# Query units of two attentions: split before the turn, and turned by a crossbar DMA instead of TensorE

## The chip, the cores and the metric

The kernel runs on one core of a Trainium2 chip. The metric is the device time of one execution in microseconds. A profile is of one execution; its times count from the start of its span.

## The reference

Four gated pairs of attention and feed-forward over x (2 batches of 256 tokens, width 512) and a context of 2 x 512 tokens. The first and the last attention are the large ones, with 32 query heads and 8 key and value heads of width 128. Cut to what matters:

```python
# first attention (weights L0), on q of the normed x, k and v of the context
q = _apply_rope((query @ wq).reshape(...), 0)
k = _apply_rope((key @ wk).reshape(...), 0)
raw = jnp.einsum('bhqd,bhkd->bhqk', q, k) / scale
attn = jax.nn.softmax(raw + mask, axis=-1)
out = jnp.einsum('bhqk,bhkd->bhqd', attn, v) ... @ wo
# last attention (weights L3), k and v of context and x together
q = rms_norm(q, q_norm_w)      # over the 128 of a head, times a weight per column
k = rms_norm(k, k_norm_w)
scores = jnp.einsum('bhgqd,bhkd->bhgqk', qg, k) * (1 / sqrt(128))
```

All of it is f32. The result is x plus the gated output of each of the eight stages in turn.

## The kernel before

An f32 product is made of three f16 ones: each operand is split into a high f16 half and a low one (the rest), and `three` (L632 to L634) multiplies high by high, high by low and low by high. ScalarE writes most high halves, VectorE or GpSimd the low ones.

The first attention is called A0, the last A3. Both run the same code with different parameters. `pe_project`, `act_project`, `dve_project` and `pool_project` make keys and values of all tokens and then the first four query units. A query unit is the product of 128 tokens with the query weights of one group of four heads (512 columns), token-major in one PSUM bank. Its path before the change:

- A0: VectorE rotates it (rope, L1539 and L1543) into `work[0]` and `work[1]`, GpSimd adds the two (L1409) in `work[0]`. A3: ScalarE squares it (L1102, which writes the squares into `work[1]`), GpSimd makes the root (L1363, L1365), VectorE scales it (L1548) into `work[0]`.
- TensorE turns it, with four f32 transposes of 128x128 (L680 for the first four units, L785 later), into bank BANK_T.
- ScalarE writes the high half of the turned unit, scaled by `qcol[:, 0:1]`, from PSUM to `m.Q[0]` (L1160, L1196), VectorE the low half to `m.Q[1]` (L1610).

Then comes the attention proper, 8 bodies. A body i handles key head i: 16 tiles (4 groups g of 128 query tokens, by 4 heads h), and in the first seven bodies it also makes the four query units of the next head. Every engine runs the same list of slots: 20 per body, 16 for tiles and 4 for units. In A0 the units are slots 7, 11, 15, 19, in A3 slots 7, 12, 16, 19. At slot n of a body the engines work on the items of slot n and of slots before it:

- TensorE: scores of the tile of slot n, or the product of the unit of slot n; then the transposes of the unit of slot n-4; then value and output steps of a group: steps 1 to 3 are the value products (L831), 4 and 5 the output products (L846, L852). Step s of a group comes s slots after the group is closed, and it is closed four slots after its last tile. Groups close at slots 7, 12, 17 and 22, so step 1 is at slots 8, 13, 18 and 3 of the next body, step 4 at slots 11, 16, 1 and 6.
- VectorE: search of the peak of the tile of slot n (L1664 in A0, L1667 in A3) or, in A0, the rotation of the unit; for slot n-1 the reciprocal (L1676), in A3 the scaling of a unit; for slot n-2 the low half of the probabilities (L1683); for slot n-4 the low half of a unit (L1610); low half of the group's output at step 3 (L1700), addition to X at step 5 (L1713).
- ScalarE: for slot n-4 the high half of a unit (L1196), at step 3 the high half of the output (L1201), the exponential of the tile of slot n (L1213) or, in A3, the squares of a unit, and the high half of one piece of the next weights (L1172, L1179).
- GpSimd: its part of a unit; for slot n-1 the high half of the probabilities (L1432, L1437); in slots 1 to 4 and 11 to 14 the low half of a piece of the next weights (L1359).
- SyncE: for slot n-2 one DMA transpose of a tile of probabilities (L552), which value step 1 of its group waits for (`landed`), and two weight loads per body (L539 at slot 6, L542 at slot 16).

Each engine takes its list in order. In A0 scores have a ring of four banks, in A3 of two.

Of the kernel before, what the change touches and what calls it, by code (L numbers as in the profile page):

```python
# [93 lines left out]
class ProjectSems:  # L94


    def __init__(self, sem, name):
# [18 lines left out]
        self.un_tp = sem(name + "_un_tp")  # L116
# [52 lines left out]
def build(nc, T, out):  # L169
    root = ExitStack()  # L170
    with root:
# [32 lines left out]
        work = [xn[:, 0:2, :], xn[:, 2:4, :]]  # L204
        xT = R.pair("xT", [P, NC, NT * P])
# [50 lines left out]
        def attention_memory(a):  # L256
# [29 lines left out]
            m.Q, m.O = late.pair("Q", [P, HG, NT * P]), late.pair("O", [P, HG, P])  # L286
# [245 lines left out]

        def turn_probabilities(sp, a, m, s, w, last_loads):


            def slot(i, n, first, units, tail):
# [9 lines left out]
                if prev and prev[1] == "tile":  # L546
                    j, _, k = prev
                    g, h = divmod(k, HG)
                    sp.wait_ge(s.probs_lo, 16 * j + k + 1)
                    if h == 0 and 4 * j + g >= 2:  # L550
                        sp.wait_ge(s.valued, 4 * j + g - 1)
                    sp.dma_start_transpose(  # L552
                        m.PT[:, g % 2, :, :, h * P:(h + 1) * P].rearrange("p x c k -> p (x c) k"),
                        m.split[:, h].rearrange("p x k -> p (x k)")).then_inc(landed[h], 16)

            for i in range(a.bodies):
# [108 lines left out]
        def pe_project(pe, a, m):  # L665
# [61 lines left out]
            unit_ready = s.un_tok if a is A0 else s.un_pre  # L727
            pe.wait_ge(s.kv_pre, 2 * tiles)
            pe.wait_ge(s.kv_lo, 4 * tiles)
            for u in range(NT + 2):  # L730
                if u < NT:
                    product(u, tok_cols(xT, u), m.wq, 0).then_inc(s.un_mm, 1)
                v = u - 2
                if v >= 0:
                    pe.wait_ge(unit_ready, v + 1)
                    if v >= 2:
                        pe.wait_ge(s.un_lo, v - 1)
                    turn(BANK_T + v % 2, work[0], v % 2).then_inc(s.un_tp, 1)
# [7 lines left out]
        def pe_attention(pe, a, m, s, V, score):  # L746
            reader = s.peaked if a is A0 else s.exped
            unit_ready = None if m is None else (m.s.un_tok if a is A0 else m.s.un_pre)

            def slot(i, n, first, units, tail):  # L750
                item = None if tail else a.back(i, n, units, tail)
                if item:
                    _, kind, k = item
                    if kind == "unit":
                        if first and k == 0:
                            pe.wait_ge(m.s.un_lo, NT)
# [6 lines left out]
                    if kind == "tile":  # L763
                        if m is not None and k % HG == 0:
                            pe.wait_ge(m.s.un_hi, NT * i + k // HG + 1)
                            pe.wait_ge(m.s.un_lo, NT * i + k // HG + 1)
# [12 lines left out]
                if prev and a is not A2:  # L779
                    j, kind, k = prev  # L780
                    if kind == "unit":
                        pe.wait_ge(m.s.un_lo, NT * (j + 1) + k)
                        pe.wait_ge(unit_ready, NT * (j + 1) + k + 1)
                        for h in range(HG):
                            last = pe.transpose(PS[:, BANK_T, h * P:(h + 1) * P],  # L785
                                                work[0][:, k % 2, h * P:(h + 1) * P], ident)
                        last.then_inc(m.s.un_tp, 1)
                elif prev:
# [330 lines left out]
        def act_project(act, a, m):  # L1119
# [34 lines left out]
            for u in range(NT + 1):  # L1154
                if u < NT and a is A3:
                    act.wait_ge(s.un_mm, u + 1)
                    act_squares(act, u, u % 2, s.un_sq)
                if u:
                    act.wait_ge(s.un_tp, u)
                    act.activation(m.Q[0][:, :, (u - 1) * P:u * P], heads(PS[:, BANK_T + (u - 1) % 2, :]),  # L1160
                                   ACT.Identity, scale=qcol[:, 0:1]).then_inc(s.un_hi, 1)
# [19 lines left out]
        def act_attention(act, a, m, s, PT, scale):  # L1181
            def slot(i, n, first, units, tail):
                prev = None if (first and n < a.lag) or (tail and n >= a.lag) else a.back(i, n - a.lag, units, tail)
                if prev:
# [9 lines left out]
                    elif kind == "unit":  # L1194
                        act.wait_ge(m.s.un_tp, NT * (j + 1) + k + 1)
                        act.activation(m.Q[0][:, :, k * P:(k + 1) * P], heads(PS[:, BANK_T, :]),  # L1196
                                       ACT.Identity, scale=qcol[:, 0:1]).then_inc(m.s.un_hi, 1)
# [17 lines left out]
                elif item and a is A3:  # L1215
                    act.wait_ge(m.s.un_mm, NT * (i + 1) + item[2] + 1)
                    act_squares(act, BANK_U, item[2] % 2, m.s.un_sq)
# [341 lines left out]
        def dve_project(dve, a, m):  # L1559
# [34 lines left out]
            for u in range(NT + 1):  # L1594
                if u < NT:
                    dve_unit(dve, a, m, u, u, u)
                if u:
                    dve_unit_lo(dve, m, u - 1, u - 1, BANK_T + (u - 1) % 2)
# [42 lines left out]
        def dve_attention(dve, a, m, s, PT, gcol):  # L1641
            def slot(i, n, first, units, tail):
# [26 lines left out]
                elif item and a is A0:  # L1669
                    dve_unit(dve, a, m, NT * (i + 1) + item[2], item[2], BANK_U)  # L1670
# [16 lines left out]
                if prev:  # L1687
# [7 lines left out]
                    elif kind == "unit":  # L1695
                        dve_unit_lo(dve, m, NT * (j + 1) + k, k, BANK_T)
# [264 lines left out]
        def _(dve):  # L1961

            dve.memset(qcol[:, 0:1], -float(P) ** -0.5).then_inc(const_ready, 1)
            dve.memset(qcol[:, 1:2], 1.0).then_inc(const_ready, 1)
# [27 lines left out]
            dve.tensor_scalar(qcol[:, 0:1], qcol[:, 0:1], float(P) ** -0.5, None, ALU.mult).then_inc(norm_ready, 1)  # L1992
# [42 lines left out]
```

## Time and profile before

| | |
|---|---|
| median of 3 runs | 1540.36 us (1536.14 to 1540.69) |
| profiled execution, its own time | 1538.64 us |
| its span, first to last instruction | 1536.8 us |
| mean granted TensorE clock | 0.943 |
| TensorE, VectorE, ScalarE, GpSimd busy | 1333.6, 1110.8, 694.7, 729.8 us |
| first score of A0, of A3 | 157.2 us, 1028.2 us |
| bodies | 45.55 us in A0, 55.0 us in A3 |

Busy time is time in which an engine has an instruction under way; issuing DMAs and waiting are not in it. Matmuls overlap, so the duration of one is longer than its distance from the next.

### The profile page before, as it was taken

How to read it: one execution, taken by the hardware profiler on the slowest of the kernel's cores; microseconds unless marked ns; L12 is line 12 of the kernel's file. 1: busy time of each engine (PE TensorE's matmuls, PEld its weight loads, DVE VectorE, ACT ScalarE, POOL GpSimd, SP SyncE). 2: the span in 40 equal slices, each digit the busy share in tenths (PEclk: the TensorE clock that was granted, in tenths of full speed). 3: DMA queues.
4: the chain of work that ended last, by engine and by line, in shares of the span. 5: the costliest groups of instructions: out<-in, count | busy, mean ns of one | idle time of the engine just before them, and what ended most of it. 6: DMA issues, size and time to landing. Idle time of an engine off the chain costs nothing.

```text
span 1536.8 us, 24226 instructions
## 1 busy us (share of the span) xinstructions
PE 1333.6 (87%) x7178; PEld 685.2 (45%) x7178; DVE 1110.8 (72%) x2138; ACT 694.7 (45%) x1695; POOL 729.8 (47%) x967
## 2 busy tenths in 40 slices
PE   4889799999999656678777998979999999999968
PEld 2444344444444223435555444534445445445444
DVE  4544788888989686768889533348888888888755
ACT  3221444544544231546657544445555555555321
POOL 2232667767766430024433333137666665766500
PEclk9999899999999876879989999999999999999989
DMA  6010576666575521400002000008868767776840
GB/s 240 22 50 6 96 151 128 133 150 144 122 150 110 110 65 47 173 1 2 1 1 110 28 28 28 0 1 167 162 135 172 150 134 166 147 163 136 155 74 28
DMA packets 380014, 149.31 MB, mean 97 GB/s; under 512 B 352121, under 2 KB 353785, under 8 KB 379442
## 3 DMA queue, kind: packets, MB, share of 16 engines
q1 hardware_dynamic: 378466, 147.96, 43.5%
q10 hardware_dynamic: 1488, 0.59, 0.1%
q8 instruction: 32, 0.52, 0.1%
q14 instruction: 28, 0.23, 0.1%
HBM read 63.58 MB, written 1.05 MB: 42 GB/s over the span
## 4 chain that ended last, share of the span: by engine, by line
PE 60%; DVE 19%; issue 9%; ACT 5%; POOL 4%; DMA 2%; DVEq 0%; ACTq 0%; POOLq 0%
PE PS L632 12%; PE PS L634 12%; PE PS L633 12%; PE PS L831 9%; PE PS L846 6%; DVE arena L1683 3%; DVE arena L1667 3%; PE PS L852 2%; PE PS L649 2%; POOL arena L1359 1%; PE PS L680 1%; DVE arena L1692 1%; POOL arena L1437 1%; DMA arena<-arena 1%; PE PS L785 1%
## 5 line engine op out<-in xcount | busy, mean ns | idle before, releaser
L632 PE MATMUL PS<-arena 128*128 128x512 f16 (+6 forms) x1164 | 433.4, 374 | 53.0 <-DVE arena L1823 16.0
L633 PE MATMUL PS<-arena 128*128 128x512 f16 (+6 forms) x1164 | 433.3, 374 | 0.0
L634 PE MATMUL PS<-arena 128*128 128x512 f16 (+6 forms) x1164 | 433.2, 374 | 0.0
L1683 DVE SCALAR_TENSOR_TENSOR arena<-arena 128x512 f16<-128x512 f32 (+1 forms) x256 | 284.3, 1110 | 21.9 <-POOL arena L1437 19.9
L1432 POOL TENSOR_TENSOR arena<-arena 128x1 f32<-128x1 f32 x320 | 136.9, 428 | 249.3 <-DVE arena L1676 246.9
L1213 ACT ACTIVATE arena<-PS,arena 128x768 f32<-128x768 f32 (+1 forms) x192 | 159.3, 829 | 194.5 <-DVE arena L1667 123.7
L831 PE MATMUL PS<-arena 128*128 128x512 f16 x960 | 237.1, 379 | 7.2 <-DMA arena<-arena 6.0
L1359 POOL TENSOR_TENSOR arena<-arena 128x512 f16<-128x512 f32 (+2 forms) x144 | 184.6, 1293 | 77.7 <-ACT arena L1117 42.2
L1437 POOL TENSOR_SCALAR arena<-arena 128x512 f16<-128x512 f32 (+1 forms) x256 | 207.6, 811 | 0.1
L632 PEld LDWEIGHTS PS<-arena 128*128 128x128 f16 (+3 forms) x1164 | 116.7, 100 | 191.9 <-issue 54.4
L1667 DVE TENSOR_REDUCE arena<-PS 128x1 f32<-128x768 f32 (+1 forms) x192 | 165.3, 861 | 44.9 <-PE PS L634 44.5
L634 PEld LDWEIGHTS PS<-arena 128*128 128x128 f16 (+3 forms) x1164 | 116.7, 100 | 128.1 <-issue 14.0
L633 PEld LDWEIGHTS PS<-arena 128*128 128x128 f16 (+3 forms) x1164 | 116.4, 100 | 124.0 <-issue 12.3
L1213 ACT ACTIVATE arena<-arena 128x512 f32<-128x512 f32 x128 | 92.1, 720 | 155.7 <-DVE arena L1664 155.5
L831 PEld LDWEIGHTS PS<-arena 128*128 (+1 forms) x960 | 93.3, 98 | 100.6 <-issue 13.1
L846 PE MATMUL PS<-arena 128*128 (+1 forms) x512 | 122.9, 383 | 16.2 <-ACT arena L1201 14.8
L1548 DVE TENSOR_TENSOR arena<-PS,arena 128x512 f32<-128x512 f32 x56 | 38.4, 687 | 76.5 <-POOL arena L1365 76.5
L1664 DVE CUSTOM_DVE_ANT_0 arena<-PS,arena 128x512 f32<-128x512 f32 x128 | 87.5, 684 | 2.4 <-issue 1.7
L1102 ACT ACTIVATE arena<-PS 128x128 f32<-128x128 f32 x224 | 58.9, 279 | 65.1 <-PE PS L634 56.0
L1363 POOL TENSOR_TENSOR arena<-arena 128x4 f32<-128x4 f32 x56 | 11.4, 204 | 153.4 <-ACT arena L1102 153.4
L846 PEld LDWEIGHTS PS<-arena 128*128 128x128 f16 x512 | 48.5, 98 | 77.4 <-ACT arena L1201 22.9
L1409 POOL TENSOR_TENSOR arena<-arena 128x512 f32<-128x512 f32 x32 | 54.1, 1690 | 55.5 <-DVE arena L1543 55.5
(200 smaller groups left out, 1834.8 us busy)
## 6 DMA issues: line engine op xcount, KB each, us to landing
arena<-x_wq SPq DMA_DIRECT2D x16, 1024.0 KB, 5.9
arena<-x_wo SPq DMA_DIRECT2D x16, 1024.0 KB, 6.3
arena<-ctx SPq DMA_DIRECT2D x2, 2048.0 KB, 10.2
arena<-x_wk SPq DMA_DIRECT2D x2, 2048.0 KB, 12.2
arena<-x_wv SPq DMA_DIRECT2D x2, 2048.0 KB, 17.1
arena<-arena SPq DMA_TRANSPOSE x256, 3.7
arena<-f_up SPq DMA_DIRECT2D x1, 4096.0 KB, 14.0
arena<-f_down SPq DMA_DIRECT2D x1, 4096.0 KB, 24.5
```

Of the source, the lines that this page charges most:

```text
L632: pe.matmul(ps, lh, rh, start=first, stop=False)
L633: pe.matmul(ps, lh, rl, start=False, stop=False)
L634: return pe.matmul(ps, ll, rh, start=False, stop=last)
L831: last = pe.matmul(PS[:, BANK_O, :], m.V[step == 2][:, tile_of(b, c), bass.ds(j * P, P)], PT[step == 3][:, c, :], start=step == 1 and c == ...
L846: pe.matmul(PS[:, BANK_Y, :], m.O[0][:, h, :], m.wo[x][:, par + h, :], start=h + x == 0, stop=False)
L1213: act.activation(dst, src, ACT.Exp, bias=peak[:, k % 4:k % 4 + 1], scale=scale, accum_out=total[:, k % 4:k % 4 + 1]).then_inc(s.exped, 1)
L1359: return pool.tensor_tensor(dst, src, hi, ALU.subtract)
L1432: pool.tensor_tensor(tinyp[:, col], inv[:, col], inv[:, col], ALU.add)
L1437: pool.tensor_scalar(m.split[:, h, 0, :], s.prob[:, prob_ring(a, k), :], inv[:, k % 4:k % 4 + 1], 1.0, ALU.mult, ALU.mult).then_inc(s.prob ...
L1664: dve.tensor_tensor_reduce(s.prob[:, k % 4, :], PS[:, bank, :], negmask[:, k // HG, :], 1.0, BIG, ALU.add, ALU.min, peak[:, k % 4:k % 4 + ...
L1667: dve.tensor_reduce(peak[:, k % 4:k % 4 + 1], PSflat[:, bank * 512:bank * 512 + a.keys], AX.X, ALU.max, negate=True).then_inc(s.peaked, 1)
L1683: dve.scalar_tensor_tensor(out=m.split[:, k % 4, 1, :], in0=s.prob[:, prob_ring(a, k), :], scalar=inv[:, k % 4:k % 4 + 1], in1=m.split[:, ...
```

## The change

The unit is split while it is still token-major, and both halves are turned together by one DMA.

- ScalarE (`act_unit_hi`) writes the high half and VectorE (`dve_unit_lo`, now a subtraction) the low half, from `work[0]` in SBUF to `halves[u % 2]`, one contiguous row of 2 x 512 f16 per token. This buffer is the space of `work[1][:, u % 2]`. Both do so in slot n for the unit of slot n-3 (before: n-4).
- SyncE (`turn_unit`) issues one DMA transpose of the 128 x 1024 f16 for the unit of slot n-4, behind the probability tile of that slot. For it the two Q halves become one tensor `m.Qs`. TensorE's transposes and the semaphore `un_tp` are gone.
- Scores wait for `un_landed`. Since the buffer is shared, the rotation of a unit (A0, VectorE) and the squares of a unit (A3, ScalarE) wait until the turn of the unit two before it has landed. This holds for the first four units too.
- The column by which a query was scaled is gone: the keys are scaled by the product of both (`qcol[:, 1:2]`), in A0 by minus the root of 1/128.

```diff
+        halves = [work[1][:, r, :].bitcast(F16).rearrange("p (x n) -> p x n", x=2) for r in range(2)]
...
+            m.Qs = late.take("Q", [P, 2, HG, NT * P], F16)
+            m.Q, m.O = [m.Qs[:, x] for x in range(2)], late.pair("O", [P, HG, P])
...
+        def turn_unit(sp, m, U, u):
+
+            sp.wait_ge(m.s.un_lo, U + 1)
+            sp.dma_start_transpose(m.Qs[:, :, :, u * P:(u + 1) * P].rearrange("p x h k -> p (x h) k"),
+                                   halves[u % 2].rearrange("p x n -> p (x n)")).then_inc(m.s.un_landed[u % 2], 16)
+
+        def unit_landed(eng, m, U):
+
+            eng.wait_ge(m.s.un_landed[U % 2], 16 * (U // 2 + 1))
...
+                prev = None if (first and n < 4) or tail else a.back(i, n - 4, units, tail)
+                if prev and prev[1] == "unit":
+                    turn_unit(sp, m, NT * (prev[0] + 1) + prev[2], prev[2])
+
+            for u in range(NT):
+                turn_unit(sp, m, u, u)
...
-            for u in range(NT + 2):
-                if u < NT:
-                    product(u, tok_cols(xT, u), m.wq, 0).then_inc(s.un_mm, 1)
-                v = u - 2
-                if v >= 0:
-                    pe.wait_ge(unit_ready, v + 1)
-                    if v >= 2:
-                        pe.wait_ge(s.un_lo, v - 1)
-                    turn(BANK_T + v % 2, work[0], v % 2).then_inc(s.un_tp, 1)
+            for u in range(NT):
+                product(u, tok_cols(xT, u), m.wq, 0).then_inc(s.un_mm, 1)
...
-                            pe.wait_ge(m.s.un_hi, NT * i + k // HG + 1)
-                            pe.wait_ge(m.s.un_lo, NT * i + k // HG + 1)
+                            pe.wait_ge(m.s.un_landed[k // HG % 2], 32 * i + 16 * (k // HG // 2 + 1))
...
-                if prev and a is not A2:
-                    j, kind, k = prev
-                    if kind == "unit":
-                        pe.wait_ge(m.s.un_lo, NT * (j + 1) + k)
-                        pe.wait_ge(unit_ready, NT * (j + 1) + k + 1)
-                        for h in range(HG):
-                            last = pe.transpose(PS[:, BANK_T, h * P:(h + 1) * P],
-                                                work[0][:, k % 2, h * P:(h + 1) * P], ident)
-                        last.then_inc(m.s.un_tp, 1)
...
                 if u < NT and a is A3:
                     act.wait_ge(s.un_mm, u + 1)
+                    if u >= 2:
+                        unit_landed(act, m, u - 2)
                     act_squares(act, u, u % 2, s.un_sq)
                 if u:
-                    act.wait_ge(s.un_tp, u)
-                    act.activation(m.Q[0][:, :, (u - 1) * P:u * P], heads(PS[:, BANK_T + (u - 1) % 2, :]),
-                                   ACT.Identity, scale=qcol[:, 0:1]).then_inc(s.un_hi, 1)
+                    act_unit_hi(act, a, m, u - 1, u - 1)
+
+        def act_unit_hi(act, a, m, U, u):
+            act.wait_ge(m.s.un_tok if a is A0 else m.s.un_pre, U + 1)
+            act.activation(halves[u % 2][:, 0, :], work[0][:, u % 2, :], ACT.Copy).then_inc(m.s.un_hi, 1)
...
+                    act.wait_ge(m.s.un_landed[item[2] % 2], 32 * (i + 1) + 16 * (item[2] // 2))
                     act_squares(act, BANK_U, item[2] % 2, m.s.un_sq)
...
                 if u < NT:
+                    if u >= 2 and a is A0:
+                        unit_landed(dve, m, u - 2)
                     dve_unit(dve, a, m, u, u, u)
                 if u:
-                    dve_unit_lo(dve, m, u - 1, u - 1, BANK_T + (u - 1) % 2)
+                    dve_unit_lo(dve, m, u - 1, u - 1)
...
-        def dve_unit_lo(dve, m, U, u, bank):
+        def dve_unit_lo(dve, m, U, u):
             dve.wait_ge(m.s.un_hi, U + 1)
-            dve.scalar_tensor_tensor(out=m.Q[1][:, :, u * P:(u + 1) * P], in0=heads(PS[:, bank, :]),
-                                     scalar=qcol[:, 0:1], in1=m.Q[0][:, :, u * P:(u + 1) * P], op0=ALU.mult,
-                                     op1=ALU.subtract).then_inc(m.s.un_lo, 1)
+            dve.tensor_tensor(halves[u % 2][:, 1, :], work[0][:, u % 2, :], halves[u % 2][:, 0, :], ALU.subtract)\
+                .then_inc(m.s.un_lo, 1)
...
+                    dve.wait_ge(m.s.un_landed[item[2] % 2], 32 * (i + 1) + 16 * (item[2] // 2))
                     dve_unit(dve, a, m, NT * (i + 1) + item[2], item[2], BANK_U)
...
-                    elif kind == "unit":
-                        dve_unit_lo(dve, m, NT * (j + 1) + k, k, BANK_T)
+                prev = None if (first and n < 3) or tail else a.back(i, n - 3, units, tail)
+                if prev and prev[1] == "unit":
+                    dve_unit_lo(dve, m, NT * (prev[0] + 1) + prev[2], prev[2])
...
-            dve.memset(qcol[:, 0:1], -float(P) ** -0.5).then_inc(const_ready, 1)
-            dve.memset(qcol[:, 1:2], 1.0).then_inc(const_ready, 1)
+            dve.memset(qcol[:, 1:2], -float(P) ** -0.5).then_inc(const_ready, 2)
...
-            dve.tensor_scalar(qcol[:, 0:1], qcol[:, 0:1], float(P) ** -0.5, None, ALU.mult).then_inc(norm_ready, 1)
+            dve.tensor_scalar(qcol[:, 1:2], qcol[:, 1:2], qcol[:, 0:1], float(P) ** -0.5, ALU.mult, ALU.mult)\
+                .then_inc(norm_ready, 1)
```

## Rows read from the trace of the kernel before

**Rows 1.** Windows: two bodies of A0, two of A3 (header line first).
```profile
core 0: us, PE busy (x) PEld busy (x) DVE busy (x) ACT busy (x) POOL busy (x), PEclk, DMA share, GB/s
288.50:334.05 45.55, 43.91 (x210) 20.51 (x209) 40.16 (x105) 21.75 (x48) 33.26 (x44) 1.00 0.64 139
334.05:379.60 45.55, 43.89 (x210) 20.47 (x208) 40.12 (x105) 21.75 (x48) 33.27 (x44) 1.00 0.66 138
...
1194.60:1249.60 55.00, 54.11 (x280) 27.43 (x280) 45.49 (x65) 29.13 (x81) 36.96 (x48) 1.00 0.74 153
```

**Rows 2.** Timeline of TensorE in A0: start, length, instruction, idle before and releaser.
```profile
334.74 1.03 PE L831 MATMUL PS<-arena 128*128 128x512 f16 x4 [0.21 <-issue]
```

**Rows 3.** Timelines of GpSimd and VectorE in A0.
```profile
327.18 1.16 POOL L1359 TENSOR_TENSOR arena<-arena 128x512 f32 x1
...
327.25 1.64 DVE L1683 SCALAR_TENSOR_TENSOR arena<-arena 128x512 f16<-128x512 f32 x1
...
330.14 1.13 DVE L1683 SCALAR_TENSOR_TENSOR arena<-arena 128x512 f16<-128x512 f32 x1
...
338.41 0.69 DVE L1539 TENSOR_TENSOR arena<-PS,arena 128x512 f32<-128x512 f32 x1 [1.72 <-PE PS L634]
```

**Rows 4.** The line of the DMA transposes, 328 to 332 us; then 1178 to 1186.
```profile
L552 SPq DMA_TRANSPOSE arena<-arena x2: 1232/1232/1233, 328.9 to 331.3; - x2
...
DMA to landing us min/median/max: 3.1/3.1/3.1
...
DMA to landing us min/median/max: 3.7/5.2/6.7
```

**Rows 5.** Timelines of TensorE and GpSimd in A3.
```profile
1151.59 0.39 PE L632 MATMUL PS<-arena 128*128 x1 [0.42 <-ACT arena L1213]
...
1142.75 1.16 POOL L1359 TENSOR_TENSOR arena<-arena 128x512 f16<-128x512 f32 x1
...
1145.62 1.15 POOL L1359 TENSOR_TENSOR arena<-arena 128x512 f16<-128x512 f32 x1
```

**Rows 6.** Timeline of VectorE in A3, slots 17 and 0.
```profile
1183.90 0.96 DVE L1667 TENSOR_REDUCE arena<-PS 128x1 f32<-128x768 f32 x1 [1.01 <-PE PS L634]
...
1191.89 0.96 DVE L1667 TENSOR_REDUCE arena<-PS 128x1 f32<-128x768 f32 x1 [1.69 <-PE PS L634]
```

**Rows 7.** Chain that ended last, in A0: start, length, what.
```profile
338.37 0.44 PE PS L785 x4
```

**Rows 8.** Single lines: duration in ns, min/median/max (L1683 from 200 to 460 us).
```profile
L1172 ACT ACTIVATE arena<-arena x56: 612/617/628, 160.3 to 1368.8; 128x512 f16<-128x512 f32 x56
...
L1610 DVE SCALAR_TENSOR_TENSOR arena<-PS,arena x64: 737/744/752, 150.3 to 1421.9; 128x512 f16<-128x512 f32 x64
...
L1556 DVE TENSOR_TENSOR arena<-arena x8: 1217/1218/1226, 23.2 to 851.7; 128x1024 f16<-128x1024 f32 x8
...
L1683 DVE SCALAR_TENSOR_TENSOR arena<-arena x93: 726/752/1640, 199.5 to 459.9; 128x512 f16<-128x512 f32 x93
```

**Rows 9.** Timeline of VectorE in A0, slots 10 to 12.
```profile
317.56 0.16 DVE L1676 RECIPROCAL arena<-arena 128x1 f32<-128x1 f32 x1 [0.19 <-ACT arena L1213]
...
319.24 0.69 DVE L1539 TENSOR_TENSOR arena<-PS,arena 128x512 f32<-128x512 f32 x1 [0.15 <-PE PS L634]
...
323.29 1.64 DVE L1683 SCALAR_TENSOR_TENSOR arena<-arena 128x512 f16<-128x512 f32 x1 [0.54 <-POOL arena L1437]
```

**Rows 10.** Timeline ahead of the bodies of A0.
```profile
146.55 0.69 DVE L1539 TENSOR_TENSOR arena<-PS,arena 128x512 f32<-128x512 f32 x1 [1.24 <-PE PS L634]
...
147.98 1.27 POOL L1409 TENSOR_TENSOR arena<-arena 128x512 f32<-128x512 f32 x1 [1.32 <-DVE arena L1543]
...
158.82 0.69 DVE L1664 CUSTOM_DVE_ANT_0 arena<-PS,arena 128x512 f32<-128x512 f32 x1
```

**Rows 11.** Timeline ahead of the bodies of A3.
```profile
1017.60 0.28 ACT L1102 ACTIVATE arena<-PS 128x128 f32<-128x128 f32 x1 [1.45 <-PE PS L634]
...
1018.82 0.20 POOL L1363 TENSOR_TENSOR arena<-arena 128x4 f32<-128x4 f32 x1 [1.30 <-ACT arena L1102]
...
1020.13 0.69 DVE L1548 TENSOR_TENSOR arena<-PS,arena 128x512 f32<-128x512 f32 x1 [1.90 <-POOL arena L1365]
...
1028.19 0.63 PE L632 MATMUL PS<-arena 128*128 128x512 f16 x1
```

More of the change, by code:

```diff
@@ L115, in __init__ @@
         self.un_tok = sem(name + "_un_tok")
-        self.un_tp = sem(name + "_un_tp")
+        self.un_landed = [sem(name + "_un_landed%d" % p) for p in range(2)]
         self.un_hi = sem(name + "_un_hi")
@@ L285, in attention_memory @@
                 late = Region(common_end)
-            m.Q, m.O = late.pair("Q", [P, HG, NT * P]), late.pair("O", [P, HG, P])
+            m.Qs = late.take("Q", [P, 2, HG, NT * P], F16)
+            m.Q, m.O = [m.Qs[:, x] for x in range(2)], late.pair("O", [P, HG, P])
             if a is A3:
@@ L726, in pe_project @@
             pe.wait_ge(s.cv_lo, 4)
-            unit_ready = s.un_tok if a is A0 else s.un_pre
             pe.wait_ge(s.kv_pre, 2 * tiles)
             pe.wait_ge(s.kv_lo, 4 * tiles)
-            for u in range(NT + 2):
-                if u < NT:
-                    product(u, tok_cols(xT, u), m.wq, 0).then_inc(s.un_mm, 1)
-                v = u - 2
-                if v >= 0:
-                    pe.wait_ge(unit_ready, v + 1)
-                    if v >= 2:
-                        pe.wait_ge(s.un_lo, v - 1)
-                    turn(BANK_T + v % 2, work[0], v % 2).then_inc(s.un_tp, 1)
+            for u in range(NT):
+                product(u, tok_cols(xT, u), m.wq, 0).then_inc(s.un_mm, 1)
         def scores_bank(a, k):
@@ L747, in pe_attention @@
             reader = s.peaked if a is A0 else s.exped
-            unit_ready = None if m is None else (m.s.un_tok if a is A0 else m.s.un_pre)
             def slot(i, n, first, units, tail):
@@ L754, in slot @@
                     if kind == "unit":
-                        if first and k == 0:
-                            pe.wait_ge(m.s.un_lo, NT)
                         pe.wait_ge(m.s.un_pre, NT * (i + 1) + k)
@@ L778, in slot @@
                     prev = None
-                if prev and a is not A2:
-                    j, kind, k = prev
-                    if kind == "unit":
-                        pe.wait_ge(m.s.un_lo, NT * (j + 1) + k)
-                        pe.wait_ge(unit_ready, NT * (j + 1) + k + 1)
-                        for h in range(HG):
-                            last = pe.transpose(PS[:, BANK_T, h * P:(h + 1) * P],
-                                                work[0][:, k % 2, h * P:(h + 1) * P], ident)
-                        last.then_inc(m.s.un_tp, 1)
-                elif prev:
+                if prev and a is A2:
                     j, _, k = prev
@@ L1193, in slot @@
                                        ACT.Copy).then_inc(s.probs_hi, 1)
-                    elif kind == "unit":
-                        act.wait_ge(m.s.un_tp, NT * (j + 1) + k + 1)
-                        act.activation(m.Q[0][:, :, k * P:(k + 1) * P], heads(PS[:, BANK_T, :]),
-                                       ACT.Identity, scale=qcol[:, 0:1]).then_inc(m.s.un_hi, 1)
+                prev = None if (first and n < 3) or tail else a.back(i, n - 3, units, tail)
+                if prev and prev[1] == "unit":
+                    act_unit_hi(act, a, m, NT * (prev[0] + 1) + prev[2], prev[2])
                 for j, g, step in a.group_steps(i, n, first, tail):
@@ L1694, in slot @@
                                           PT[0][:, g % 2, :, h * P:(h + 1) * P], ALU.subtract).then_inc(s.probs_lo, 1)
-                    elif kind == "unit":
-                        dve_unit_lo(dve, m, NT * (j + 1) + k, k, BANK_T)
+                prev = None if (first and n < 3) or tail else a.back(i, n - 3, units, tail)
+                if prev and prev[1] == "unit":
+                    dve_unit_lo(dve, m, NT * (prev[0] + 1) + prev[2], prev[2])
                 for j, g, step in a.group_steps(i, n, first, tail):
```

## The prediction, made before the changed kernel was run

> **What bounds the kernel now.** I read the page first, then the windows of one repetition of each big attention, then each engine's timeline through it, and the chain last. Averages over the span mix stages with other limits, so the windows count. A repetition ("body") of the first attention lasts 45.55 us with TensorE busy 43.9, VectorE 40.2 and GpSimd 33.3; one of the last attention 55.0 us with 54.1, 45.5 and 37.0 [rows 1]. TensorE is nearly full in both. The question is what its few waits hang on, since a saving ahead of such a wait is lost.
>
> TensorE's timeline shows them, the same in every body. In the first attention there are two for ScalarE's output split (slots 6 and 1) and one of 0.21 us at slot 18 [rows 2]. Slot 18 is value step 1 (L831), which needs the probability tile of slot 13 landed. VectorE wrote that tile's low half at 330.14 for 1.13 us [rows 3], SyncE issued its turn at 331.3, and there a turn lands 3.1 us after its issue [rows 4]: 334.4 and the hand-over. So slot 18 hangs on VectorE and the DMA already, with TensorE 0.2 us ahead. At slot 19 it is VectorE that waits, 1.72 us at 338.41, for TensorE [rows 3]: from slot 18 to slot 2 TensorE sets the pace. In the last attention TensorE waits twice for an exponential, at slots 5 and 6 (0.42 us) [rows 5], behind a stretch in which VectorE and GpSimd hand each other probability tiles; elsewhere VectorE waits for TensorE (1.01 us at 1183.90) [rows 6].
>
> **What is removed.** Four f32 transposes per unit, 0.44 us on the chain [rows 7]. There are 28 units in the bodies of each attention and 4 ahead of each. If TensorE kept all of it in the bodies, 56 x 0.44 = 24.6 us would go. The splits move from PSUM to SBUF: ScalarE's to a shape that L1172 has, 0.62 us; VectorE's from 0.74 us (L1610) to an operation with two SBUF inputs. No row has that at 512 columns; with 1024 it takes 1.22 us (L1556) [rows 8], so between 0.61 and 0.74, of which I take 0.68. What changes is place and company. ScalarE no longer waits for the transposes, which is worth nothing where nobody waits for it. The key scale takes the other column: same instructions on the same operands, zero.
>
> **Company.** L1683, also with two SBUF inputs, takes 0.73 us alone and up to 1.64 [rows 8]. At 327.25 it starts 0.07 us behind a GpSimd subtraction of 1.16 us and ends 0.55 us after it [rows 3]: it waited the subtraction out. L1610, which reads PSUM, stays within 0.737 to 0.752 us in 64 cases. So a low split on SBUF takes between 0.68 and 0.68 + 1.1 us, and holds up GpSimd's next operation by up to 0.68.
>
> The Trainium skill ("SBUF — State Buffer", section "Who interferes with whom") states this as an exclusive lock on a port pair, taken by a VectorE instruction with two SBUF inputs against a GpSimd instruction that reads SBUF. Without such a lock the sum below would lose 0.6 us in each body of both attentions and 0.5 us at the start, and come to +1.4 us instead of +10.3; the trace sides with the lock.
>
> **First attention, per body.** Units sit at slots 7, 11, 15, 19. TensorE turned them at 11, 15, 19 and 3; VectorE's low splits move from there to 10, 14, 18 and 2.
> - Slot 19: the transposes lie in the stretch that TensorE paces: -0.44.
> - Slots 11 and 15: TensorE reaches slot 18 0.88 us earlier and waits there; the landing decides. VectorE splits unit 0 now before the rotation of unit 1 (slot 11) instead of behind it. There it has 0.19 + 0.15 us of idle [rows 9], so the rotation starts some 0.5 us later (0.68, plus 0.15 for GpSimd's operation in hand, less 0.34), and with it GpSimd's addition and the next probability tile. Unit 1 is now split in slot 14, ahead of the tile of slot 13, behind which it used to run: 0.8 us more, the same 0.68 and 0.15. Together +1.3 us on the landing, bounds 0 (it all fits in idle) and 1.9 (each split waits out a subtraction).
> - Slot 3: this saving, and the split now at slot 2, lie in VectorE's stretch ahead of the wait at slot 6; the number of its operations before the search of slot 4 stays: 0, at worst +0.5.
>
> Net +0.86, and over the seven bodies that make units +6.0.
>
> **Last attention, per body.** Units sit at slots 7, 12, 16, 19. The transposes of slots 11, 16 and 0 lie where VectorE waits for TensorE, and the low splits at 10, 15 and 19 have idle about them (1.01 and 1.69 us [rows 6]): 3 x 0.44 = -1.3. The split at slot 15 runs behind the tile of slot 13 here. The transposes of slot 3 lie in VectorE's stretch and give nothing. In it a slot takes 2.87 us, the distance of GpSimd's subtractions, 1142.75 and 1145.62 [rows 5]. The low split now falls in slot 2, beside the residual addition, and as GpSimd is full there, 0.6 us of it reach the exponential for which slot 6 waits: +0.6 (bounds 0 and 1.2). Net -0.7, seven times: -4.9.
>
> **Ahead of the bodies.** Before, four units went through two banks on TensorE. Now a unit's halves lie in two buffers, so the third unit waits for the landing of the first, the fourth for that of the second: two landings of 3.1 us stand in a row. First attention: the second rotation starts at 146.55, and 1.43 us later GpSimd's addition of 1.27 [rows 10], so it takes 1.36. 146.55 + 1.36 + 0.68 (split) + 3.1 + 1.36 + 0.68 + 3.1 + 1.36 = 158.2; addition 1.27, high split 0.62 and low split 0.68 make 160.8, and 0.5 for an addition and a split in each other's way 161.3, when the first search can start. It started at 158.82 [rows 10]: +2.5. Last attention: the squares take 1.22 us, the root on GpSimd 1.31, and the second scaling (0.69) starts at 1020.13 [rows 11]. 1020.13 + 0.69 + 0.68 + 3.1 = 1024.6; + (1.22 + 1.31 + 0.69 + 0.68 + 3.1) = 1031.6; + 1.22 + 1.31 + 0.69 = 1034.8 for the first score, which stood at 1028.19: +6.7. Both: +9.2, bounds +6 (another 1 to 2 us hidden by what else holds the first slots) and +12 (a landing of 3.7 [rows 4], four in a row, 2.4 more).
>
> **DMA.** Four turns more per body beside sixteen. The DMA engines are busy 0.64 to 0.66 of a first-attention body and 0.74 of a last-attention one [rows 1]; at a quarter more turns that is about 0.8 and 0.9 at most. An issue holds SyncE 1.23 us [rows 4], in slots of over 2 us on average. A unit's turn is issued behind the probability tile of its own slot, and its scores come eight slots later or more. The nearest deadline is the last attention's slot 19, whose squares write the buffer that slot 16 turns, right behind a weight load, where a landing took 6.7 us [rows 4]; ScalarE may wait 1 to 2 us, ahead of a VectorE idle of 1.69. I take nothing. Without that cover it is 1 us per body, 7 us.
>
> **Sum.** 2.5 + 6.7 + 6.0 - 4.9 = +10.3 us. The profiled execution took 1538.6 us around its span of 1536.8, and the median of the runs is 1540.4; the sum gives 1549 from the one, 1551 from the other. I say 1550.0 (+0.6%). The forecast's own range is 1544 to 1558.
>
> **Rivals.**
> - TensorE keeps its saving: 24.6 us less the 9.2 of the starts, 1525. For it: 96 to 98% busy, and VectorE's 5 us of idle per body. Against: slot 18 waits already, so the landing there would have to come 0.9 us earlier, not later. The milder form, in which the last attention keeps all 1.75 us and the first its 0.44, is 1540.4 + 9.2 - 12.3 - 3.1 = 1534. It decides from the point where VectorE's idle takes up all of the displaced splits. Chance 0.17.
> - The displaced splits fit in ahead of slot 18 (0 instead of +1.3) and the rest is as forecast: 10.3 - 9.1 = +1.2, 1541.6. For it: another idle of 0.54 us, behind GpSimd, in that stretch [rows 9]. Against: that idle moves along with GpSimd's addition. Chance 0.2.
> - The turns crowd the DMA engines. If value step 1 waits 1 us more in one group of each of 14 bodies, +14 on top: 1564; in more groups, more. For it: the 6.7 us behind a load. Against: the average share and the order of issue. Chance 0.11.
> - The forecast: 0.52.
>
> A time within 0.3% (4.6 us) of 1540.4 can't be told from no change. The first rival is faster, the second the same, the others slower but for the forecast's edge: faster 0.17, same 0.24, slower 0.59. The range reaches from the milder form of the first rival to the mild one of the third: 1533 to 1564.
>
> **What would show it.** L785 gone; the last attention's first score 6.7 us later behind its products; bodies of 46.4 and 54.3 us for 45.55 and 55.0; at slot 18 TensorE idle about 2.4 us until a DMA; low splits of 0.68 us, stretched where GpSimd subtracts. Bodies of 44 and 53.3 us would prove me wrong on the displaced splits, waits of value step 1 at slots 8 or 13 on the DMA, and starts under 5 us late on the two landings.

## The result and the profile after

The changed kernel takes 1559.9 us in the median (1557.9 to 1562.1, four runs), the kernel before 1538.3 beside it (1535.9 to 1540.7, four runs): ratio 1.0132, 95% interval 1.011 to 1.0153, so 1.3% slower. The forecast said 1550.0, slower by 9.6 us than the 1540.4 it started from; the two medians are 21.7 us apart (19.6 from 1540.4). The profiled execution spans 1556.1 us against 1536.8, 19.3 more, and those are what can be placed in the program. "After" is the changed kernel; its line numbers differ a little (L826 is value steps 1 to 3, L841 and L847 output steps 4 and 5, L1611 the low split of a unit, L1684 that of a tile, L1408 and L1436 GpSimd's addition and high part of a tile).

| where | forecast | after less before |
|---|---|---|
| context load and rotation ahead of A0's start | 0 | -1.2 |
| start of A0 (four units, up to the first search) | +2.5 | +2.3 |
| seven A0 bodies | +6.0 | 7 x 1.27 = +8.9 |
| between the attentions | 0 | -1.7 |
| start of A3 (up to the first score) | +6.7 | +6.7 |
| A3 bodies with units | -4.9 | +0.5 in the first, 0.0 in the others |
| last body of A3 | 0 | +3.6 |

The sum of the right column is 19.1. The rows ahead of A0 and between the attentions hold nothing of the change; I take them for what two executions differ by (the first rotation of A0 starts at 142.78, 143.96 and 144.48 us in the traces of after, before and e1).

Windows of one A0 body, one A3 body and a stretch of A3's last body, after (columns as in [rows 1]):
```profile
348.80:395.60 46.80, 42.62 (x192) 18.40 (x193) 40.37 (x104) 20.85 (x49) 35.01 (x45) 1.00 0.75 157
1100.05:1155.23 55.18, 52.88 (x264) 25.47 (x265) 46.27 (x65) 28.54 (x81) 38.34 (x48) 1.00 0.89 172
1430.00:1450.00 20.00, 16.96 (x86) 8.04 (x84) 16.98 (x27) 8.76 (x18) 11.76 (x14) 0.98 1.00 211
```
Against [rows 1] TensorE is busy 1.2 to 1.3 us less a body (four transposes are 1.76 us on the chain), and the body is no shorter. GpSimd is busy 1.4 to 1.8 us longer with about as many instructions: it is being held. The DMA share went from 0.66 to 0.75 and from 0.74 to 0.89.

TensorE's waits in one A0 body, after (slot 1, 3, 6, 7, 17, 18 and 1 again):
```profile
348.80 1.90 PE L841 MATMUL PS<-arena 128*128 x8 [0.50 <-ACT arena L1199]
...
353.46 1.02 PE L826 MATMUL PS<-arena 128*128 128x512 f16 x4 [0.61 <-DMA arena<-arena]
...
358.95 1.25 PE L841 MATMUL PS<-arena 128*128 x5 [0.80 <-ACT arena L1199]
...
361.31 0.38 PE L649 MATMUL PS<-arena 128*128 128x512 f16 x1 [0.46 <-POOL arena L1358]
...
385.57 1.04 PE L847 MATMUL PS<-arena 128*128 x4 [0.49 <-DVE arena L1702]
...
388.46 1.03 PE L826 MATMUL PS<-arena 128*128 128x512 f16 x4 [1.21 <-DMA arena<-arena]
...
395.61 0.60 PE L841 MATMUL PS<-arena 128*128 x2 [0.50 <-ACT arena L1199]
```
The period is 395.61 - 348.80 = 46.81. Slot 18 waits for the DMA, 1.21 us where [rows 2] have 0.21. New are slots 3, 7 and 17.

VectorE and GpSimd in that body, after, about the low splits of slots 2 and 10:
```profile
352.48 1.63 DVE L1684 SCALAR_TENSOR_TENSOR arena<-arena 128x512 f16<-128x512 f32 x1
354.04 0.68 DVE L1611 TENSOR_TENSOR arena<-arena 128x512 f16<-128x512 f32 x1
...
371.24 0.68 DVE L1611 TENSOR_TENSOR arena<-arena 128x512 f16<-128x512 f32 x1
...
376.48 1.64 DVE L1684 SCALAR_TENSOR_TENSOR arena<-arena 128x512 f16<-128x512 f32 x1 [1.32 <-POOL arena L1436]
```
```profile
354.14 1.13 POOL L1436 TENSOR_SCALAR arena<-arena 128x512 f16<-128x512 f32 x1
...
356.98 0.69 POOL L1436 TENSOR_SCALAR arena<-arena 128x512 f16<-128x512 f32 x1
...
371.35 1.13 POOL L1436 TENSOR_SCALAR arena<-arena 128x512 f16<-128x512 f32 x1
...
373.87 1.76 POOL L1408 TENSOR_TENSOR arena<-arena 128x512 f32<-128x512 f32 x1 [1.39 <-DVE arena L1542]
...
376.42 2.71 POOL L1358 TENSOR_TENSOR arena<-arena 128x512 f32 x2
```
Each low split takes its bare 0.68 us. GpSimd's L1436, which otherwise takes 0.69, starts 0.10 us behind it and takes 1.13; four times that 0.44 us is the 1.8 by which GpSimd is busy longer. The idle of VectorE ahead of the low half of the tile of slot 10 (written in slot 12) is 1.32 us here; before it was 0.54 [rows 9].

The start of A3 and the squares of slot 19, after (ScalarE, then TensorE):
```profile
1032.88 0.28 ACT L1097 ACTIVATE arena<-PS 128x128 f32<-128x128 f32 x1 [5.34 <-DMA arena<-arena]
1039.86 0.28 ACT L1097 ACTIVATE arena<-PS 128x128 f32<-128x128 f32 x1 [5.32 <-DMA arena<-arena]
...
1206.52 0.28 ACT L1097 ACTIVATE arena<-PS 128x128 f32<-128x128 f32 x1 [0.96 <-DMA arena<-arena]
```
```profile
1043.14 0.61 PE L649 MATMUL PS<-arena 128*128 128x512 f16 x1 [12.12 <-DVE arena L1547]
...
1162.06 0.39 PE L649 MATMUL PS<-arena 128*128 x1 [0.43 <-ACT arena L1211]
...
1165.37 0.39 PE L649 MATMUL PS<-arena 128*128 x1 [0.86 <-ACT arena L1211]
...
1168.23 0.39 PE L649 MATMUL PS<-arena 128*128 x1 [0.42 <-ACT arena L1211]
...
1182.51 1.90 PE L841 MATMUL PS<-arena 128*128 x8 [0.17 <-issue]
...
1448.47 1.87 PE L826 MATMUL PS<-arena 128*128 128x512 f16 x6 [2.38 <-DMA arena<-arena]
```
Units 2 and 3 of the start each wait 5.3 us for a landing. The first score comes behind 12.12 us of idle on TensorE, and its matmuls run at the lower clock: 0.61 us for one that takes 0.38 to 0.39 at the full 2.4 GHz. In an A3 body the squares of slot 19 wait 0.96 us for the turn of unit 1; exponentials are late at slots 4, 5 and 6 (0.43, 0.86, 0.42), where before there were two waits (0.33 and 0.42). The last row is in the last body.

### The profile page after: what moved, and what is told of

Its sections match the earlier page's. It is cut to its first block, busy times and chain, and to the rows that moved or that the text cites. A ratio compares the mean times of both kernels' runs of the same rounds, so it can differ in the third digit from the quotient of the medians.

```text
span 1556.1 us, 23739 instructions
## 1 busy us (share of the span) xinstructions
PE 1313.8 (84%) x6922; PEld 653.7 (42%) x6922; DVE 1115.3 (72%) x2137; ACT 683.3 (44%) x1695; POOL 753.0 (48%) x967
## 4 chain that ended last, share of the span: by engine, by line
PE 46%; DVE 18%; issue 16%; POOL 12%; ACT 5%; DMA 2%; POOLq 0%; DVEq 0%; ACTq 0%
PE PS L649 10%; PE PS L650 10%; PE PS L651 10%; PE PS L826 6%; POOL arena L1436 5%; PE PS L841 4%; POOL arena L1431 3%; DVE arena L1684 2%; POOL arena L1358 2%; DVE arena L1667 2%; PE PS L666 2%; DVE arena L1693 1%; DMA arena<-arena 1%; PE PS L847 1%; PE PS L697 1%
## 5 line engine op out<-in xcount | busy, mean ns | idle before, releaser
L649 PE MATMUL PS<-arena 128*128 128x512 f16 (+6 forms) x1164 | 435.1, 375 | 79.0 <-ACT arena L1211 16.5
L1684 DVE SCALAR_TENSOR_TENSOR arena<-arena 128x512 f16<-128x512 f32 (+1 forms) x256 | 291.6, 1139 | 40.3 <-POOL arena L1436 37.2
L826 PE MATMUL PS<-arena 128*128 128x512 f16 x960 | 237.8, 380 | 24.5 <-DMA arena<-arena 24.3
L1436 POOL TENSOR_SCALAR arena<-arena 128x512 f16<-128x512 f32 (+1 forms) x256 | 228.3, 892 | 0.1
L826 PEld LDWEIGHTS PS<-arena 128*128 (+1 forms) x960 | 92.6, 98 | 126.1 <-issue 35.9
L841 PE MATMUL PS<-arena 128*128 (+1 forms) x512 | 121.3, 380 | 15.7 <-ACT arena L1199 12.7
L841 PEld LDWEIGHTS PS<-arena 128*128 128x128 f16 x512 | 48.0, 97 | 80.6 <-ACT arena L1199 21.8
L1408 POOL TENSOR_TENSOR arena<-arena 128x512 f32<-128x512 f32 x32 | 55.2, 1725 | 53.9 <-DVE arena L1542 53.9
```

The costliest lines, as they stand in the source:

```text
L649: pe.matmul(ps, lh, rh, start=first, stop=False)
L826: last = pe.matmul(PS[:, BANK_O, :], m.V[step == 2][:, tile_of(b, c), bass.ds(j * P, P)], PT[step == 3][:, c, :], start=step == 1 and c == ...
L841: pe.matmul(PS[:, BANK_Y, :], m.O[0][:, h, :], m.wo[x][:, par + h, :], start=h + x == 0, stop=False)
L1436: pool.tensor_scalar(m.split[:, h, 0, :], s.prob[:, prob_ring(a, k), :], inv[:, k % 4:k % 4 + 1], 1.0, ALU.mult, ALU.mult).then_inc(s.prob ...
L1684: dve.scalar_tensor_tensor(out=m.split[:, k % 4, 1, :], in0=s.prob[:, prob_ring(a, k), :], scalar=inv[:, k % 4:k % 4 + 1], in1=m.split[:, ...
```

## The experiments

All but the last (e13) start from the changed kernel. The kernel before took 1538.0 us beside the first four, 1540.3 beside the next four and 1539.5 beside the last two. Each ratio is to the kernel before run beside it; e12 and e13 ran on another chip than the others. Bodies are distances between TensorE's rows of slot 1.

**Own buffers at the start (e1_start).** The first two units of each attention are split into the space of the probability ring, which is unused then.
```diff
+            m.start = [m.prob[:, u, 0:512].bitcast(F16).rearrange("p (x n) -> p x n", x=2) for u in range(2)]
+        def buffer_of(m, U, u):
+            return m.start[u] if isinstance(U, int) and U < 2 else halves[u % 2]
...
-                    if u >= 2:
-                        unit_landed(act, m, u - 2)
```


> Only the starts of both attentions differ from the changed kernel: the first two of the four units ahead of the bodies are split in a buffer of their own (the space of the probability ring, unused then), so no unit waits there for the landing of another. If the two landings in a row are what the starts cost, the first search of the first attention comes about 3 us earlier than in the changed kernel (at or a bit ahead of where the kernel before has it), the last attention's first score 6 to 9 us earlier, the bodies keep their 46.8 and 55.0 us, and the time is 1546 to 1551. Rival: the starts are late through the splits themselves and the locked operations; then no more than 2 us come back and the time stays at 1558 or more.

1543.4 us (ratio to before 1.0032, 1.0017 to 1.0047), 16.5 less than the changed kernel and a little more than expected. Bodies stay at 46.8 and 55.0. The first scaling and the first score of A3 in it (VectorE, TensorE):
```profile
1022.11 0.69 DVE L1555 TENSOR_TENSOR arena<-PS,arena 128x512 f32<-128x512 f32 x1 [7.16 <-POOL arena L1372]
```
```profile
1030.70 0.39 PE L654 MATMUL PS<-arena 128*128 128x512 f16 x1 [3.39 <-DVE arena L1555]
```
From the first scaling to the first score 8.6 us; after it is 17.3 (1025.83 to 1043.14), so 8.7 us hung on the two landings in a row. Slot 1 of the first attention comes 3.6 us earlier than after (345.16 for 348.80). The gain goes on behind the first score: TensorE has been idle 3.39 us there and not 12.12, its first matmul takes 0.39 us for 0.61, and over the 10 us from the first score on the granted clock is 1.00 in e1, 0.83 after and 0.84 before. Slot 1 of the second body comes 14.1 us earlier (1085.97 for 1100.05) where the score was 12.4 ahead. So 1.6 us of what e1 gives go with the higher clock; no run takes the clock apart from the landings.

**Splits one slot later (e2_lag4).** The place they have before.
```diff
-                prev = None if (first and n < 3) or tail else a.back(i, n - 3, units, tail)
+                prev = None if (first and n < 4) or tail else a.back(i, n - 4, units, tail)
```


> Only the place of the splits in the bodies differs from the changed kernel: both splits of a unit run one slot later, in slots 11, 15, 19 and 3 again, where the kernel before has them; the turn is issued one slot later too where it has to wait. Theory of the displacement: slot 18 then waits less for the probability tile of slot 13, and the first attention's bodies fall from 46.8 to 45.1 to 45.7 us, the last one's from 55.0 to 54.3 to 54.7; in all 10 to 15 us less than the changed kernel, 1545 to 1550. Rival, contention for DMA or for the locked port wherever the split runs: bodies within 0.3 us of those of the changed kernel, and a time of 1556 or more.

1563.3 us, slower than the changed kernel; bodies 47.2 and 55.6. The expectation failed. Two of its low splits, and GpSimd's addition beside the first:
```profile
328.26 1.75 DVE L1611 TENSOR_TENSOR arena<-arena 128x512 f16<-128x512 f32 x1
...
338.67 1.75 DVE L1611 TENSOR_TENSOR arena<-arena 128x512 f16<-128x512 f32 x1
```
```profile
327.71 1.76 POOL L1408 TENSOR_TENSOR arena<-arena 128x512 f32<-128x512 f32 x1 [1.48 <-DVE arena L1542]
```
In the late place the split starts inside the unit's own addition on GpSimd, waits it out, and takes 1.75 us. The early slot costs something, but the old slot costs more now that the split reads SBUF twice.

**Without the lock (e4_psum), and without lock and displacement (e8_late_psum).**
```diff
-            dve.tensor_tensor(halves[u % 2][:, 1, :], work[0][:, u % 2, :], halves[u % 2][:, 0, :], ALU.subtract)\
+            dve.tensor_tensor(halves[u % 2][:, 1, :], work[0][:, u % 2, :], PS[:, BANK_T, :], ALU.subtract)\
```


> The low split of a unit takes its second operand from a PSUM bank and not from the high half on SBUF, so that VectorE reads SBUF only once; the low half of the queries is then not that of the reference, and nothing else changes. Theory of the lock between VectorE with two SBUF inputs and GpSimd: no low split over 0.75 us, GpSimd's additions and subtractions beside a split back at their 1.27 and 0.90 us instead of 1.64 and 1.35, first-attention bodies 0.3 to 0.9 us shorter than the changed kernel's 46.8, last-attention ones 0.2 to 0.6 shorter than 55.0, the whole 4 to 10 us faster, 1550 to 1556. Rival, it is the order of the splits alone that counts: bodies within 0.1 us of the changed kernel's, 1558 to 1561.

> Two edits on the changed kernel: both splits of a unit stand one slot later, in slots 11, 15, 19 and 3 as in the kernel before, and the low split takes its second operand from a PSUM bank (so the low half of the queries is not that of the reference). What is left of the change on VectorE and GpSimd is then the same work in the same slots as before, without a lock. Theory, lock and displacement together are the whole loss in the first attention's bodies: they fall to 45.0 to 45.6 us (the lock alone gave 46.3, the late place alone 47.2), the last attention's to 54.2 to 54.8, and the time is 1546 to 1551. Rival, the DMA turns themselves cost the rest: the first attention's bodies stay at 46.0 or more, with TensorE waiting for a DMA at slot 3 or 18.

In both the low half of the queries is not the right one, so they serve for times alone. e4: 1556.7 us (1554.5 to 1557.0), just past the expected range; A0 bodies 46.33, A3 bodies 54.8 on average; low splits 0.672 to 0.686 us in all 64 cases. e8: 1552.7 us; A0 bodies 45.60, A3 bodies 55.2; its time and its A3 body miss the expectation. TensorE in an A0 body of e8:
```profile
302.39 1.02 PE L826 MATMUL PS<-arena 128*128 128x512 f16 x4 [0.62 <-DMA arena<-arena]
...
308.03 1.90 PE L841 MATMUL PS<-arena 128*128 x8 [0.95 <-ACT arena L1199]
...
336.14 1.03 PE L826 MATMUL PS<-arena 128*128 128x512 f16 x4 [0.59 <-DMA arena<-arena]
...
343.29 1.90 PE L841 MATMUL PS<-arena 128*128 x8 [0.50 <-ACT arena L1199]
```
So the A0 body can be taken apart:

| low split | early slot | slot of before |
|---|---|---|
| one SBUF input | 46.33 (e4) | 45.60 (e8) |
| two SBUF inputs | 46.81 (after) | 47.2 (e2) |

The kernel before has 45.5. The second SBUF input costs 0.5 us in the early slot and 1.6 in the late one; the early slot by itself costs 0.7; and with both gone the body is that of before, so the missing transposes are worth nothing there. For A3 the same table reads 54.8 and 55.2, 55.1 and 55.6: the late slot is no better in either row.

**The load behind the turns (e6_load).** The weight load of slot 16 is issued behind both turns of its slot.
```diff
-                if units and not tail and n == 16 and i + 2 < G:
-                    sp.wait_ge(m.s.cv_lo, 8 * (i + 1) + 8)
-                    sp.dma_start(m.stage, query_weights(w, i + 2)).then_inc(m.s.ld_w, 16)
...
                     turn_unit(sp, m, NT * (prev[0] + 1) + prev[2], prev[2])
+                if units and not tail and n == 16 and i + 2 < G:
+                    sp.wait_ge(m.s.cv_lo, 8 * (i + 1) + 8)
+                    sp.dma_start(m.stage, query_weights(w, i + 2)).then_inc(m.s.ld_w, 16)
```


> Only the order on SyncE's queue differs from the changed kernel: the weight load that a slot holds is issued behind the turn of the probability tile and behind the unit's turn, not ahead. Theory: the squares of slot 19 in the last attention no longer wait 0.96 us for the landing of unit 1's turn behind that load, the body loses 0.3 to 0.5 us (55.0 to 54.6), the whole 2 to 4 us, 1556 to 1558. Rival: that wait is covered and the body stays at 55.0; or the load itself now comes late and TensorE waits for it, then slower than 1561.

1556.0 us (1554.9 to 1557.2), 3.9 less. The squares of slot 19 no longer wait for a DMA in any body, and the A3 body is 54.37, 0.7 shorter. Slot 1 in two successive bodies of e6:
```profile
1209.94 1.90 PE L841 MATMUL PS<-arena 128*128 x8 [0.20 <-issue]
...
1264.28 1.90 PE L841 MATMUL PS<-arena 128*128 x8 [0.17 <-issue]
```

**One attention alone (e9_last_only), and the versions put together (e11_both_tuned, e10_last_tuned).** e9 and e10 turn A0's units on TensorE again, with Copy and a subtraction on the PSUM bank; e10 and e11 add the edits of e1 and e6.
```diff
+                if prev and a is A0:
+                    j, kind, k = prev
+                    if kind == "unit":
+                        pe.wait_ge(m.s.un_lo, NT * (j + 1) + k)
...
+                late = 4 if a is A0 else 3
```


> Only the last attention's units are turned by the DMA; the first attention's go through TensorE again, with the splits on PSUM in the slots of the kernel before. By the parts read from the trace the first attention gives back its start (2.3 us) and seven bodies of 1.3 (8.9): 1549 to 1551 for the changed kernel's 1560, bodies of 45.5 and 55.0 us. Rival: what the parts miss is spread over the middle of the program, and less than 8 us come back.

> Both attentions turned by the DMA as in the changed kernel, the first two units of each start split in a buffer of their own, and the weight load of slot 16 issued behind both turns. If the two edits add up: 1543.4 less 4, 1538 to 1541, within what can be told from the kernel before; bodies 46.8 and 54.4 us. Rival: they overlap and it stays at 1543.

> Only the last attention's units are turned by the DMA; its first two units are split in a buffer of their own, and the weight load of slot 16 is issued behind both turns of its slot. If the parts add up: 1550 of the last-attention-only kernel, less the 10 us that the own buffers gave at the last attention's start, less 4 for the load order: 1534 to 1538, a little faster than the kernel before, with bodies of 45.5 and 54.4 us. Rival: the gains overlap, and it stays at 1540 or above.

e9: 1550.3 us (1.0073, 1.0055 to 1.0091), A0 bodies 45.5; 9.6 less than after in the medians, where the parts say 11.2; each beside its own kernel before, they are 10.0 and 21.7 slower, 11.6 apart. One A3 body of it is 56.7 instead of 55.05; there the squares of slot 19 wait 2.70 us for the DMA. e11: 1537.8 us, ratio 0.9992 (0.9982 to 1.0002), no different from before. e10: 1533.4 us, ratio 0.9956 (0.9941 to 0.9971), faster than before.

**The last body (e12_loads_late, e13_before_late).**
```diff
-                if not first and not units and not tail and n == 2:
+                if not first and not units and not tail and n == (2 if a is A0 else 12):
                     last_loads()
```


> The kernel with only the last attention turned by the DMA, its own start buffers and its late weight load, and one edit more: in the last body of the last attention the three loads for the router are issued in slot 12 and not in slot 2, where they lie between two unit turns and the tiles' turns. Theory: they and the unit turns together are what fills the DMA engines there, so TensorE's wait of 3.3 us for a DMA early in that body goes, and the time falls by 2 to 4 us, to 1530 to 1532. Rival: the turns alone fill the engines and the wait stays, or the loads come late for the router and it is 1534 or more.

> Control: the kernel before, with that same move of the three loads and nothing of the change. TensorE's waits for a DMA in that body are 0.36 and 0.62 us there. Theory: without the unit turns there is little to win, within 1.5 us of the kernel before. Rival: the loads alone are the trouble, and it gains as much as the other.

e12: 1530.0 us (1529.5 to 1530.7), ratio 0.9937 (0.9923 to 0.9951), the fastest. e13: 1538.6, ratio 0.9992 (0.9979 to 1.0004): nothing, so this is a cost that came with the unit turns. TensorE's waits for the DMA and the window of the last body in e10, then in e12, and last the window of the kernel before in the same place:
```profile
1423.89 2.20 PE L857 MATMUL PS<-arena 128*128 128x512 f16 x6 [3.32 <-DMA arena<-arena]
...
1457.45 5.73 PE L857 MATMUL PS<-arena 128*128 128x512 f16 x18 [2.16 <-DMA arena<-arena]
```
```profile
1402.00:1426.00 24.00, 20.01 (x101) 9.61 (x99) 19.14 (x29) 9.53 (x19) 12.38 (x18) 0.97 1.04 198
```
```profile
1421.60 1.46 PE L857 MATMUL PS<-arena 128*128 128x512 f16 x6 [1.59 <-DMA arena<-arena]
...
1445.30 4.04 PE L857 MATMUL PS<-arena 128*128 128x512 f16 x18 [1.68 <-DMA arena<-arena]
```
```profile
1402.00:1426.00 24.00, 21.74 (x113) 10.61 (x111) 19.92 (x31) 10.47 (x21) 14.51 (x20) 1.00 0.89 157
```
```profile
1412.00:1436.00 24.00, 23.60 (x127) 12.09 (x126) 21.09 (x33) 11.28 (x22) 14.56 (x20) 1.00 0.94 188
```
The wait falls from 3.32 to 1.59 and the DMA share from full (the row says 1.04) to 0.89; the granted clock is 0.97 in the one and 1.00 in the other. From slot 1 of the last body to the first row behind the attention it is 62.99 us in e10, 57.91 in e12, 60.45 after, 56.78 in the kernel before and 56.80 in e13: the move takes back 5.1 of the 6.2 us that this body of e10 had lost. Clock is part of it: behind the wait of 2.16 us the granted clock is 0.72 (1456 to 1462), and 18 matmuls take 5.73 us that take 4.04 in e12. The medians are 3.4 apart, 2.7 when each is taken beside its own kernel before, and there the intervals of the two ratios overlap; the traces are the stronger evidence.

## Why the prediction was right, and where it was not

The sign held, and the mechanism in the main: TensorE's saving is lost to VectorE, GpSimd and the landings, and the starts pay for two landings each. The size was half of what came: 1559.9 lies inside the range of 1533 to 1564 and outside the forecast's own 1544 to 1558. Three terms carry the miss: TensorE's 0.44 at slot 19 of A0, the squares behind the weight load in A3, and A3's last body. One by one:

- **Starts, +9.2:** measured +9.0 in the trace; e1 shows that it hangs on the two landings, and taking them away gives more back (16.5 us in the medians), as the start is then shorter than TensorE's own: 8.6 us from scaling to score in A3, 17.3 after, 10.6 before. The forecast had no term for the clock, which stands at 0.84 before and 0.83 after behind the first score of A3, and at 1.00 in e1.
- **A0, slot 19, -0.44 each body: wrong.** I took the stretch from slot 18 to slot 2 for TensorE's. TensorE did gain 0.42 there: from the unit's rotation to slot 1 it takes 3.49 us after (392.12 to 395.61) and 3.91 before (338.41 to 342.32). But the next value step at slot 3 waits for a chain that starts at the end of the unit's product and holds no transpose: rotation, GpSimd's addition, GpSimd's high part, VectorE's low part, turn, landing. That chain stands where it stood, and slot 3 waits 0.61 us for it. e8, with the same 0.62 and a body of 45.6, shows all four transposes to be worth nothing in A0.
- **A0, the displaced splits, +1.3:** what the experiments give is 0.7 for the slot and 0.5 for the second SBUF input, +1.2, so this term was right in size. With the -0.44 struck out the forecast body is +1.3; measured it is +1.27, the seven +8.9. The sign that was named for it missed: slot 18 waits 1.21 us and not 2.4, as slots 3, 7 and 17 now wait 0.61, 0.46 and 0.49 us ahead of it.
- **The lock's form.** I had priced the split as held up (0.15 us each time) and GpSimd only by a bound of 0.68; in the changed kernel the split never is (0.677 to 0.693 us in 64 cases), and GpSimd's L1436 is stretched in its place, 1.13 us for 0.69. The price of the whole was too high as well: the prediction puts 8.9 us on the lock (+1.4 instead of +10.3), though its own A0 terms hold only 0.3 us of it a body and not 0.6; e4, without the second SBUF input, is 3.3 us faster than the changed kernel in the medians. The Trainium skill ("SBUF — State Buffer", section "Who interferes with whom") says that a VectorE instruction with at most one SBUF input, outside the 2-port performance modes, doesn't contend with GpSimd. The runs agree: with the second input from PSUM the split stays at 0.67 to 0.69 us even in the slot where with two SBUF inputs it took 1.75.
- **A3 bodies, -0.7 each: mis-sized, 0.0.** The named risk, squares of slot 19 behind the weight load, was set to nothing and costs 0.7: moving the load gives 54.37. That this is close to the forecast 54.3 is in part luck, as two misses cancel. Of the three transposes TensorE kept some: from slot 6 to the next slot 1 it takes 42.17 us after (42.21 in e6) and 43.14 before, 0.97 (0.93) for the 1.3 I counted. At slot 11 an idle of 0.17 us stands now that was not there before. The low split in slot 2 costs less than was said: the stretch of slots 2 to 6 is 0.85 longer after, but only 0.26 in e6, where the squares are not late (forecast for the split 0.6).
- **A3's last body, +3.6: not in the sum.** This was the rival of crowded DMA engines, which I priced by the average share of a body. The shares stayed at 0.75 and 0.89 in the bodies, and in the A3 body above, at 0.89, the longest wait of a value step for the DMA is 0.23 us; but in the last body the three router loads fall between two unit turns and the share was 0.94 already in the kernel before. e12 and e13 show that the loads cost this time only together with the unit turns.

The rival that TensorE keeps its saving falls with e8 and e11; the one in which the displaced splits fit into idle falls with e8 against e4.

Open: why the A3 body in e8 is 55.2 and not below e4's 54.8. The squares of slot 19 wait 1.25 to 1.47 us for the DMA in it, 0.96 to 1.23 in the changed kernel, which would explain some 0.3 us; it wasn't tried with the load moved. Of the 16.5 us of e1 the two traces show 11.6 as difference of spans, but 14.5 up to the first row behind the last attention (1475.92 for 1490.46); the other 2.9 are lost again in the stages behind it, in what was the slowest of e1's executions (1546.3), and why is open.

## What to carry to other kernels

Work taken from an engine that looks full pays only if the next thing it waits for doesn't stand still: follow that wait's chain back, and count the saving only if the removed work lies in it. A split moved from PSUM to SBUF on VectorE gets a second SBUF input, so look at what GpSimd does in that slot; here the slot that was earlier in the order of the data, and free of GpSimd's addition, was the cheaper one by 0.4 us a body. When a turn goes to the DMA, give the first units buffers of their own, issue turns ahead of bulk loads, and look for the one stretch where the engines are already at 0.9, not at the mean.

## What the runs showed of the hardware

- A DMA turn of a 128 x 1024 f16 tile lands 3.0 to 4.8 us after its issue (median 3.4, 64 cases) and holds SyncE 1.23 to 2.67 us (median 1.35).
- Two SBUF operands on VectorE against GpSimd cost whoever comes second: GpSimd's 0.69 us operation becomes 1.13 behind a 0.68 us split, the 0.68 us split becomes 1.75 behind GpSimd's addition.
- In the last body, with the DMA share at 1.0 over 20 to 24 us, TensorE waits 2.4 to 3.3 us once for a landing; at 0.89 it waits 1.6. The share alone doesn't tell the wait: the kernel before has 0.94 there and waits 0.36 us.
- Behind some of TensorE's waits its granted clock is lower. After 12.12 us of idle a matmul takes 0.61 us for 0.39 (after against e1, where the idle was 3.39), and after 2.16 us in the last body of e10 the clock is 0.72 over 6 us; after 1.68 us in e12 the same 18 matmuls run at full clock (4.04 us for 5.73).
